# Output steps placed between a unit's logits

### What does this kernel compute?

```python
def _L0_ffn_ref(oldx, W_in, b_in, W_out):
    ...
    logits = x @ W_in.T + b_in
    decisions = (logits > 0).astype(jnp.int32).reshape(B, PAR, N_NODES)
    acts = jax.nn.silu(logits).reshape(B, PAR, N_NODES)
    ...
    for d in range(DEPTH):
        ...
        current = (current - cur_platform) * 2 + moves + next_platform
        dmap = dmap + jax.nn.one_hot(current, N_NODES, dtype=acts.dtype)
    masked = acts * jax.lax.stop_gradient(dmap)
    out = masked.reshape(B, WIDTH) @ W_out.T
    ...
x = x + _L0_attn_a_ref(_layernorm(x, axis=-1), L0_attn_a_Q, L0_attn_a_K, L0_attn_a_VO)
x = x + _L0_ffn_ref(_layernorm(x, axis=-1), L0_ffn_W_in, L0_ffn_b_in, L0_ffn_W_out)
x = x + _L0_attn_b_ref(_layernorm(x, axis=-1), L0_attn_b_W_write, L0_attn_b_W_read, L0_attn_b_decay, L0_attn_b_log_alpha)
x = x + _L0_ffn_ref(_layernorm(x, axis=-1), L0_ffn_W_in, L0_ffn_b_in, L0_ffn_W_out)
```

### What was edited?

In odd units from n = 3 on, the first of the two output steps stands behind the second logit tile instead of behind the fourth and the other work that followed it. In even units from n = 2 on, it stands behind the penalty products, ahead of the fourth logit tile. In unit 1 it stays where it was; the second output step and all else keep their places.

```diff
             def unit(i, q):
                 n = UNITS * i + q
+                before = i if q else i - 1
                 for j in range(3):
                     if n == 1 and j == 0:
                         a_output(2, range(TILES // 2, TILES))
                     if n == 1 and j == 2:
                         a_output(3)
                     logits(i, q, j)
+                    if q % 2 and j == 1 and n > 1:
+                        outputs(before, 2 * q - 2)
                 if n == 0:
                     for b in range(BPG):
                         a_turn(GROUPS - 1, b)
                 if q % 2 == 0:
                     penalise(i, q)
+                    if n:
+                        outputs(before, (2 * q - 2) % STEPS)
                 logits(i, q, 3)
                 if n == 0:
                     return
...
-                before = i if q else i - 1
                 if n == 1:
                     pe.wait_ge(wout_low, 4)
-                outputs(before, (2 * q - 2) % STEPS)
+                    outputs(before, 0)
                 if q == 0 and mixes(i - 1):
                     mix_scores(i - 1)
```

### What did one profiled run look like?

One profiled execution on the slowest core, in us unless ns is written; L12 is line 12 of the kernel. 1 busy time (PEld: TensorE's weight loads), 2 busy tenths in 40 slices (PEclk: granted clock), 3 DMA queues, 4 the chain that ended last, 5 costly groups with the idle time before them and its releaser, 6 DMA issues.

```text
span 250.0 us, 3518 instructions
## 1 busy us (share of the span) xinstructions
PE 243.2 (97%) x1168; PEld 193.5 (77%) x1184; DVE 202.8 (81%) x431; ACT 187.0 (75%) x275; POOL 185.7 (74%) x143
## 2 busy tenths in 40 slices
PE   8999999899999999999999999999999999999994
PEld 3689887687878787878878787878888677777772
DVE  3999789997979695979969695979769795868793
ACT  2488778889889766869946995869944995778671
POOL 2452466998989897779969799679949787778760
PEclk9999999999999999999999999999999999999999
DMA  6900000000000000000000000000000001000101
GB/s 214 427 22 3 1 0 3 0 0 1 4 0 0 0 3 0 0 0 4 1 0 0 0 3 0 0 0 3 14 29 3 0 0 43 0 3 0 42 0 42
DMA packets 5202, 5.40 MB, mean 22 GB/s; under 512 B 385, under 2 KB 4673, under 8 KB 4929
## 3 DMA queue, kind: packets, MB, share of 16 engines
q1 hardware_dynamic: 4672, 4.78, 5.3%
q10 hardware_dynamic: 512, 0.40, 0.5%
HBM read 4.14 MB, written 1.05 MB: 21 GB/s over the span
## 4 chain that ended last, share of the span: by engine, by line
PE 83%; DVE 9%; POOL 2%; issue 2%; ACT 1%; another core or an unknown queue 1%; DVEq 0%
PE ps L977 32%; PE ps L940 10%; PE ps L942 10%; PE ps L941 10%; PE ps L834 4%; PE ps L874 3%; PE ps L891 3%; DVE leaf_side L714 2%; DVE act_buf L696 2%; PE ps L973 2%; POOL al L337 2%; PE ps L906 1%; PE ps L851 1%; PE ps L861 1%; PE ps L1028 1%
## 5 line engine op out<-in xcount | busy, mean ns | idle before, releaser
L337 POOL TENSOR_TENSOR al<-act_buf,ah 128x1024 fp32r<-128x1024 f32 x62 | 147.8, 2407 | 34.4 <-ACT ah L480 34.4
L480 ACT CAST ah<-act_buf 128x1024 fp32r<-128x1024 f32 x62 | 65.2, 1051 | 1.9
L472 ACT ACTIVATE act_buf<-act_buf 128x1024 f32<-128x1024 f32 x47 | 49.7, 1058 | 19.5 <-DVE act_buf L696 19.5
L940 PE MATMUL ps<-xh,win_lo 128*128 128x512 f32 x128 | 54.7, 427 | 0.0
L977 PE MATMUL ps<-ah,wout_lo 128*128 128x512 f32 x128 | 52.2, 408 | 0.0
L942 PE MATMUL ps<-xh,win_hi 128*128 128x512 f32 x128 | 50.5, 395 | 0.0
L977 PE MATMUL ps<-ah,wout_hi 128*128 128x512 f32 x128 | 50.4, 394 | 0.0
L941 PE MATMUL ps<-xl,win_hi 128*128 128x512 f32 x128 | 50.4, 394 | 0.0
L714 DVE SCALAR_TENSOR_TENSOR leaf_side<-ps,nbias,side 128x512 bf16<-128x512 f32 x64 | 43.8, 742 | 0.0
L696 DVE SCALAR_TENSOR_TENSOR act_buf<-ps,col_sb,leaf_side 128x512 f32<-128x512 f32 x64 | 43.4, 741 | 0.0
L977 PE MATMUL ps<-al,wout_hi 128*128 128x512 f32 x128 | 40.6, 397 | 0.2 <-POOL al L337 0.2
(11 more groups left out here) (111 smaller groups left out, 305.9 us busy)
## 6 DMA issues: line engine op xcount, KB each, us to landing
xs<-in_x SPq DMA_DIRECT2D x4, 256.0 KB, 4.1
act_buf<-in_w_in SPq DMA_DIRECT2D x1, 1024.0 KB, 6.8
act_buf<-in_w_out SPq DMA_DIRECT2D x1, 1024.0 KB, 8.7
out_tokens<-xs SPq DMA_DIRECT2D x3, 256.0 KB, 2.2
bits<-in_bits_c SPq DMA_DIRECT2D x1, 576.0 KB, 9.7
sq_sb<-in_squares ACTq DMA_DIRECT2D x1, 256.0 KB, 3.9
out_tokens<-xs SPq DMA_DIRECT2D x2, 128.0 KB, 1.8
qk_sb<-in_q_k ACTq DMA_DIRECT2D x1, 64.0 KB, 3.2
```

The costliest lines, as they stand in the source:

```text
L337: nc.gpsimd.tensor_tensor(al[:, a, :, :], act_buf[:, a, :, :], ah[:, a, :, :].bitcast(F32), ALU.subtract).then_inc(low_ready, 1)
L472: nc.scalar.activation(act_buf[:, t % ABUF, :, :], act_buf[:, t % ABUF, :, :], ACT.Silu).then_inc(pair_acts, 1)
L480: nc.scalar.copy(ah[:, a, :, :], act_buf[:, a, :, :]).then_inc(high_ready, 1)
L940: nc.tensor.matmul(bank, lo, rhi, start=start, stop=False)
```

### How long did it take before?

| what | value |
|---|---|
| time, median of 3 runs | 252.3 us (252.16 to 252.54) |
| profiled execution: its time, its span | 251.84 us, 250.0 us |
| granted TensorE clock over the span | 1.000 |
| TensorE matmul busy | 243.2 us, 97%, 1168 instructions |
| VectorE busy | 202.8 us, 81% |
| ScalarE busy | 187.0 us, 75% |
| GpSimd busy | 185.7 us, 74% |
| the chain that ended last | PE 83%, DVE 9%, POOL 2%, issue 2%, ACT 1% |

### What was expected?

TensorE's back-to-back matmuls were taken to bound the steady state, so reordering could only remove or add waits. Copy stalls of 4.2 to 6.6 us, with small terms cancelling, gave 257.4 us, range 255.0 to 259.4.

### Faster or slower?

The edit cost 3.0% of the run time.

| | before | after |
|---|---|---|
| time, median | 252.42 us (252.16 to 252.61, 4 runs) | 259.81 us (259.51 to 260.53, 4 runs) |
| ratio, 95% interval | | 1.0298 (1.028 to 1.0316) |
| profiled execution: time, span | 251.84 us, 250.0 us | 260.53 us, 258.7 us |
| granted TensorE clock | 1.000 | 1.000 |

The change costs 7.4 us. The matmuls are the same: both pages count 1184 weight loads, though 16 matmul records are missing from the page before. Less of the chain that ended last lies on TensorE: it was 83% before and is 56% now, while ScalarE rose from 1% to 18% and VectorE from 9% to 17%.

The account below looks back on a forecast made before the run.

Parts of the forecast that it names:

- Main cause: First output step of a round, in odd units: TensorE stalls until ScalarE has copied the previous sum out of the bank.
- The term of the copy: Stalls at step 0 in the seven rounds that have a predecessor: 4.2 to 6.6 us together.
- Four rounds that also hold the mix: Step 0 in four mixing rounds: a loss of 0.6 to 0.9 us each, with VectorE and ScalarE pushed back a little.
- The base: Step 0 in the second unit of a round: wants to start at 147.85, copy ends at 148.37, stall about 0.55 us.
- The other three rounds: Step 0 in the three rounds without mixing: a loss of 0.6 to 1.0 us each.
- the small terms: Fourth logits' leaf-side waits gone, minus 0.4 us; last unit's leaf products held back, plus 0.4; said to cancel.
- Waits of a unit's fourth logit tile for leaf sides: In three late units, 0.29 us on the weight load, about 0.13 on the chain: would go, minus 0.4 us.
- The end: Last unit: late logits hold back the third leaf product and the subtraction TensorE needs, plus 0.4 us.
- The way it might have ended not slower: ScalarE reaches the copy about a microsecond earlier, only leaf-side waits go: 251.9 us; chances faster 0.04, same 0.04.

### Why the prediction missed its range

The forecast was 257.4 us with a range of 255.0 to 259.4; the change took 259.81, against 252.42 before. The direction and the main cause were forecast; the sum was too small.

**Main cause, as forecast.** TensorE now waits at the first output step of a round until ScalarE has copied the last round's sum out of the bank: 6.30 of the 7.4 us are lost in the units where that step stands. The net runs in eight rounds of four units (n = 0 to 31, q = 0 to 3 in a round), and a round's output steps 0 to 7 add up in one bank; step 0 runs in unit q = 1. It starts a new sum there, so it waits for ScalarE's copy of the old one. The change brought step 0 forward, so that TensorE reaches it 1.39 us into the unit, and the copy ends 1.0 to 3.0 us into it. With only step 0 moved the kernel took 258.28 us; with only step 0 put back, 253.29; and with the whole change kept but the copy issued ahead of a 1.05 us instruction on ScalarE (in rounds 3 to 6 also ahead of another copy of some 0.58 us), 253.60. The page called Perfetto Trace Analysis in the Trainium skill says, in its section on matmuls, that independent groups of matmuls should rotate through different PSUM banks, so that the evacuation of one overlaps the next group's matmuls. The trace agrees as far as one bank goes: TensorE idled 0.46 to 1.50 us at step 0 in six of seven rounds. No run here gave the sums a second bank. The run with the early copy shows that an earlier place in ScalarE's order was enough here.

**The term of the copy, reckoned at 4.2 to 6.6 us, measured 6.30.** It lay inside its bounds in part by luck: of seven rounds only round 1 lay inside its own, five lay above and one took nothing. The middle of the bounds, 5.4 us, would have given 257.7 us; the forecast of 257.4 was not quite that. Four rounds that also hold the mix (rounds 2 to 5) were put at 0.6 to 0.9 us each. Three took 1.03 to 1.04. The stall was said to return in each of the seven rounds, and in round 2 it did not: the unit before is long there, with the mix scores in it (7.34 us on TensorE, 6.49 in round 1), but the timeline shows on ScalarE no work yet for the net's second pass, and the copy ended 1.0 us into the unit (91.23 - 90.23). Three parts make the 1.04:

- The base was 0.55 us in the forecast and should have been 0.76. The unit's start was read from the chain of waits, 146.46, the copy's end from the timeline, 148.37. In the timeline that first matmul starts at 146.22, so step 0 wanted to start at 146.22 + 1.39 = 147.61. Here TensorE's pieces of the chain lie some 0.24 us later than the matmuls' starts in the timeline, so the two views may not be mixed in one difference.
- From the copy's end to the first matmul pass 0.15 us (151.85 to 152.00); about 0.1 was reckoned, from no row.
- The copy itself ends 0.14 us later in the unit, 2.29 in place of 2.15 us. With only step 0 moved it ended at 2.17 and these rounds lost 0.91 us, with only step 0 put back it ended at 2.30 (148.90 - 146.60): the lateness comes with the other moved steps. It begins behind the fourth logits of even units: VectorE's leaf sides, which follow that logit, start 5.50 us into unit 14, where they started 5.37 us into it before and 5.36 with step 0 moved alone.

The other three rounds were put at 0.6 to 1.0 us; they took 0.69, 1.48 and 1.02. In round 6 ScalarE's copy already ended 3.0 us into the unit before the change (203.94 - 200.94); that row was not used for the sum. The unit before has no mix scores any more (6.81 us, 7.70 in round 4), but ScalarE still has the work for the second pass. One row from the timeline before, one from that after:

```profile
203.35 0.59 ACT L495 COPY ffd<-ps 128x512 f32<-128x512 f32 x1
```

```profile
209.65 0.47 PE L977 MATMUL ps<-ah,wout_lo 128*128 128x512 f32 x1 [1.50 <-ACT ffd L495]
```

**The step that failed outright: the small terms were said to cancel; together they cost 1.1 us.** With the copy's 6.30 us alone the time would have been 258.7 us, inside the range; with these 1.1 on top it is past it. Had the copy's term been at its middle, the range would have held even so.

- Waits of a unit's fourth logit tile for leaf sides (VectorE, L714, which reads the bank that this tile is written to) were to go in three late units, for 0.4 us. They went, but a wait of the same size took their place: the output step that now stands between the logits needs GpSimd's low part sooner. In unit 27 the weight load idled 0.29 us for the leaf side before, and 0.28 us for GpSimd after, one row from each timeline:

```profile
215.40 0.19 PEld L940 LDWEIGHTS ps<-xh,win_lo 128*128 128x128 f32 x1 [0.29 <-DVE leaf_side L714]
```

```profile
222.69 0.30 PEld L977 LDWEIGHTS ps<-al,wout_hi 128*128 128x128 f32 x2 [0.28 <-POOL al L337]
```

From the first logits of unit 27 to those of unit 28 it took 5.71 us before and 5.68 after: 0.03 won, not 0.13.

- The end was to lose 0.4 us; it lost 0.62. The third leaf product was held up 0.38 us, as reckoned, but the block of leaf products already started 0.14 us later in the unit (247.38 - 245.27 = 2.11 us, 1.97 before), which the forecast left out. With step 0, unit 3's step and the last unit's step put back, 0.19 remained, and the block still started 2.11 us into the unit (240.31 - 238.20).
- Unit 4 was not seen at all: it started 0.26 us late. In unit 3 the late third logit holds the leaf products, VectorE makes the low part of round 1's input (`xl`, L573) behind them, and unit 4 cannot start without it. The timeline after:

```profile
57.36 1.41 DVE L696 SCALAR_TENSOR_TENSOR act_buf<-ps,col_sb,leaf_side 128x512 f32<-128x512 f32 x2 [0.71 <-PE ps L942]
...
58.69 0.68 DVE L573 TENSOR_TENSOR xl<-ps,xh 128x512 fp32r<-128x512 f32 x1
...
59.42 0.18 PEld L940 LDWEIGHTS ps<-xh,win_lo 128*128 128x128 f32 x1 [0.54 <-DVE xl L573]
59.43 0.50 PE L940 MATMUL ps<-xh,win_lo 128*128 128x512 f32 x1
```

Before, the same subtraction started at 56.48 and ended at 57.16, ahead of the unit's start at 57.90:

```profile
56.48 0.68 DVE L573 TENSOR_TENSOR xl<-ps,xh 128x512 fp32r<-128x512 f32 x1
```

With unit 3's step put back as well the delay went. The other 0.22 us of the 1.1 lie in units 4 (0.08) and 24 (0.14), where the forecast had no term.

**The way it might have ended not slower** was a copy that comes about a microsecond earlier by itself. It came 0.14 us later in rounds 3 to 5. Only when its place in ScalarE's program was changed did the stall go, and even then the kernel stayed 0.44% (0.29 to 0.59%) slower than before: the new order won next to nothing on TensorE, and the small losses stayed.

### What carries over to other kernels?

Moving a block forward moves all its waits: for its inputs and for the place it writes to. Read for each wait, in one and the same view, when its releaser ends within every period, not only in the two that look typical, and look in the releasing engine's program for what stands ahead of it. Whoever has a matmul-bound kernel with no gaps between its matmuls can win by a new order only what waits it has now; what is pushed back pays on the other engines.

### What did the runs show of the hardware?

A stalled accumulation did not get its weights early: at 152.00 the weight load started 0.03 us ahead of its matmul, where in the unbroken stream it starts some 0.23 us ahead (93.71 for the matmul at 93.94 in round 2, which did not wait). In all six stalls the load started 0.03 to 0.04 us ahead of its matmul, and 0.14 to 0.15 us passed from the copy's end to the first matmul. That the late load makes up this time is not shown.

The stretch of the kernels up to unit 3, which the change hardly touches, differed by up to 1.27 us between the profiled executions. The difference of two spans (8.7 us) was therefore no measure of the change; the medians (7.4 us) and the staircase were.
